# Gates applied to expert rows as they leave their slot; the end adds token row and both expert rows with identity matmuls

## What was changed

The gates of a tile are spread to one value per expert (`G8`, 8 floats per token) and stored behind the token's row in `xrow`, whose rows grow from 2048 to 2080 bytes. The slot's gather brings them along; VectorE picks the value of the slot's expert (`gsl`). VectorE adds the bias in PSUM, and ScalarE writes `YB` with the gate as its scale. At the end TensorE adds the token row and the two expert rows in PSUM by matmuls with the identity, VectorE takes mean and variance from PSUM with `bn_stats`, and the normed halves are read from PSUM.

```diff
+XROW = 1040
+XROWF = XROW // 2
...
-    xrow = nc.dram_tensor("xrow", [2048, 1024], BF16, kind="Internal").ap()
+    xrow = nc.dram_tensor("xrow", [2048, XROWF], F32, kind="Internal").ap()
...
-        XG = [BIG[:, 55296 + i * 1024:55296 + (i + 1) * 1024] for i in range(10)]
+        XG = [BIG[:, 55296 + i * XROW:55296 + (i + 1) * XROW] for i in range(10)]
...
-        gate = sb("gate", 2 * NT, F32)
+        gate = sb("gate", 2, F32)
+        G8 = sb("G8", 64, F32)
...
+        CP = [[PA[:, 0:512], PA[:, 512:1024]], [PB[:, 0:512], PB[:, 512:1024]], [PC[:, :], PD[:, :]]]
...
+            def gate_row(t):
+                e.wait_ge(s["v_g8"], t + 1)
+                e.dma_start(out=xrow[cs(t), 512:XROWF],
+                            in_=G8[:, cs(t % 8, 8)]).then_inc(s["d_g8"], 16)
...
-                    e.dma_start(out=xrow[cs(t - 1), :], in_=xpt[:, cs(t - 1, 1024)]).then_inc(s["d_xr"], 16)
+                    e.dma_start(out=xrow[cs(t - 1), 0:512], in_=xpt[:, cs(t - 1, 1024)].bitcast(F32)).then_inc(s["d_xr"], 16)
+                if t > 1:
+                    gate_row(t - 2)
+            gate_row(NT - 3)
...
             preload(e, 1, WROW, wot)
             e.wait_ge(s["v_xp"], NT - 1)
-            e.dma_start(out=xrow[cs(NT - 2), :], in_=xpt[:, cs(NT - 2, 1024)]).then_inc(s["d_xr"], 16)
+            e.dma_start(out=xrow[cs(NT - 2), 0:512], in_=xpt[:, cs(NT - 2, 1024)].bitcast(F32)).then_inc(s["d_xr"], 16)
             e.wait_ge(s["v_xp"], NT)
-            e.dma_start(out=xrow[cs(NT - 1), :], in_=xpt[:, cs(NT - 1, 1024)]).then_inc(s["d_xr"], 16)
+            e.dma_start(out=xrow[cs(NT - 1), 0:512], in_=xpt[:, cs(NT - 1, 1024)].bitcast(F32)).then_inc(s["d_xr"], 16)
             preload(e, 2, 0, wit)
             e.wait_ge(s["p_wo"], 2 * NT)
             preload(e, 2, WROW, wot)
+            for t in range(NT - 2, NT):
+                gate_row(t)
             for j in range(NS):
-                e.wait_ge(s["v_y"], j + 1)
+                e.wait_ge(s["a_y"], j + 1)
                 e.dma_start(out=yrow[cs(CHUNK[j]), :], in_=YB[j % 2]).then_inc(YSS[j % 2], 16)
...
             e.wait_ge(s["d_xr"], 16 * NT)
+            e.wait_ge(s["d_g8"], 16 * NT)
...
                         e.wait_ge(s["p_mxt"], ahead - 9)
+                        e.wait_ge(s["v_gsl"], ahead - 9)
...
-                    e.wait_ge(s["v_cr"], t - 3)
+                    e.wait_ge(s["p_c"], t - 3)
...
-                    e.wait_ge(s["v_y"], j)
+                    e.wait_ge(s["a_y"], j)
...
+            def add_x(t):
+                if t < 2:
+                    e.wait_ge(s["v_hb"], NS)
+                elif t == 2:
+                    e.wait_ge(s["a_y"], NS)
+                else:
+                    e.wait_ge(s["v_cx"], t - 2)
+                    e.wait_ge(s["a_cx"], t - 2)
+                for half in range(2):
+                    e.matmul(CP[t % 3][half], idbf[:, :], xpt[:, t * 1024 + half * 512:t * 1024 + half * 512 + 512],
+                             start=True, stop=False)
+
+            def add_y(t):
+                for k in range(2):
+                    e.wait_ge(s[f"d_yg{k}{t % 4}"], 16 * (t // 4 + 1))
+                    for half in range(2):
+                        i = e.matmul(CP[t % 3][half], idbf[:, :], YG[k][t % 4][:, cs(half, 512)],
+                                     start=False, stop=(k == 1))
+                i.then_inc(s["p_c"], 1)
+
+            add_x(0)
+            add_x(1)
+            for t in range(NT):
+                add_y(t)
+                if t + 2 < NT:
+                    add_x(t + 2)
...
+            def y_out(j):
+                e.wait_ge(s["v_gsl"], j + 1)
+                e.wait_ge(s["v_y"], j + 1)
+                if j >= 2:
+                    e.wait_ge(YSS[j % 2], 16 * (j // 2))
+                g = gsl[:, j % 4:j % 4 + 1]
+                e.activation(YB[j % 2][:, 0:512], PC[:, :], AF.Copy, scale=g)
+                e.activation(YB[j % 2][:, 512:1024], PD[:, :], AF.Copy, scale=g).then_inc(s["a_y"], 1)
+
             for j in range(NS):
                 e.wait_ge(s["v_hb"], j + 1)
                 if j >= 2:
@@ -932,29 +985,23 @@
                 if j > 0:
                     e.wait_ge(s["p_y"], j)
                 e.activation(HT, T0[:, :], AF.Copy).then_inc(s["a_ht"], 1)
-            def square_sum(t):
-                st = cst4[t % 3]
-                e.wait_ge(s["v_cr"], t + 1)
-                e.drain()
-                e.activation(S[:, 0:1024], CR[t % 3], AF.Square, accum_out=st[:, 1:2])
-                e.activation(st[:, 2:3], st[:, 0:1], AF.Square, scale=1.0 / 1024).then_inc(s["a_csq"], 1)
-
-            square_sum(0)
+                if j > 0:
+                    y_out(j - 1)
+            y_out(NS - 1)
...
             for t in range(NT):
                 st = cst4[t % 3]
                 e.wait_ge(s["v_cvar"], t + 1)
-                e.activation(st[:, 5:6], st[:, 4:5], AF.Ln, bias=epsv[:, 0:1])
-                e.drain()
-                e.activation(st[:, 6:7], st[:, 5:6], AF.Exp, scale=-0.5).then_inc(s["a_crs"], 1)
-                e.drain()
-                e.activation(st[:, 7:8], st[:, 3:4], AF.Copy, scale=st[:, 6:7])
+                e.activation(st[:, 15:16], st[:, 13:14], AF.Ln, bias=epsv[:, 0:1])
+                e.drain()
+                e.activation(st[:, 16:17], st[:, 15:16], AF.Exp, scale=-0.5).then_inc(s["a_crs"], 1)
+                e.drain()
+                e.activation(st[:, 17:18], st[:, 14:15], AF.Copy, scale=st[:, 16:17])
                 if t >= 3:
                     e.wait_ge(OOUT[t % 3], 16 * (t // 3))
                 e.drain()
-                e.activation(CO[t % 3][:, 0:512], CR[t % 3][:, 0:512], AF.Identity,
-                             bias=st[:, 7:8], scale=st[:, 6:7]).then_inc(s["a_cx"], 1)
-                if t + 1 < NT:
-                    square_sum(t + 1)
+                e.activation(CO[t % 3][:, 0:512], CP[t % 3][0], AF.Identity,
+                             bias=st[:, 17:18], scale=st[:, 16:17]).then_inc(s["a_cx"], 1)
...
-                e.tensor_scalar(gate[:, 2 * r:2 * r + 2], ex8[:, 0:2], sm[:, 1:2], None,
-                                ALU.mult, ALU.bypass)
+                e.tensor_scalar(gate[:, 0:2], ex8[:, 0:2], sm[:, 1:2], None, ALU.mult, ALU.bypass)
+                if r >= 8:
+                    e.wait_ge(s["d_g8"], 16 * (r - 7))
+                e.drain()
+                e.tensor_scalar(G8[:, cs(r % 8, 8)], Mk[:, 0:8], gate[:, 0:1], None, ALU.mult, ALU.bypass)
+                e.drain()
+                e.scalar_tensor_tensor(G8[:, cs(r % 8, 8)], Mk[:, 8:16], gate[:, 1:2], G8[:, cs(r % 8, 8)],
+                                       ALU.mult, ALU.add).then_inc(s["v_g8"], 1)
...
+                e.tensor_tensor(OH, ej[:, 1:NS + 1].unsqueeze(2).broadcast_to([128, NS, 8]),
+                                iota8.unsqueeze(1).broadcast_to([128, NS, 8]), ALU.is_equal)
...
+                if j >= 4:
+                    e.wait_ge(s["a_y"], j - 3)
+                e.scalar_tensor_tensor(cnt[:, :], XG[j % 10][:, 1024:XROW].bitcast(F32), 1.0, OH[:, CHUNK[j], :],
+                                       ALU.mult, ALU.mult, accum_out=gsl[:, j % 4:j % 4 + 1]).then_inc(s["v_gsl"], 1)
...
                 e.wait_ge(s["p_y"], j + 1)
-                if j >= 2:
-                    e.wait_ge(YSS[j % 2], 16 * (j // 2))
-                e.tensor_tensor(YB[j % 2][:, 0:512], PC[:, :], wout_of(j, 8192, 512), ALU.add)
-                e.tensor_tensor(YB[j % 2][:, 512:1024], PD[:, :], wout_of(j, 8704, 512),
-                                ALU.add).then_inc(s["v_y"], 1)
-            def combine(t):
+                e.tensor_tensor(PC[:, :], PC[:, :], wout_of(j, 8192, 512), ALU.add)
+                e.tensor_tensor(PD[:, :], PD[:, :], wout_of(j, 8704, 512), ALU.add).then_inc(s["v_y"], 1)
+
+            def stats(t):
                 st = cst4[t % 3]
+                e.wait_ge(s["p_c"], t + 1)
                 if t >= 3:
-                    e.wait_ge(s["v_cx"], t - 2)
                     e.wait_ge(s["a_cx"], t - 2)
-                e.wait_ge(s[f"d_yg0{t % 4}"], 16 * (t // 4 + 1))
-                e.scalar_tensor_tensor(CR[t % 3], YG[0][t % 4], gate[:, 2 * t:2 * t + 1],
-                                       xpt[:, cs(t, 1024)], ALU.mult, ALU.add)
-                e.wait_ge(s[f"d_yg1{t % 4}"], 16 * (t // 4 + 1))
-                e.drain()
-                e.scalar_tensor_tensor(CR[t % 3], YG[1][t % 4], gate[:, 2 * t + 1:2 * t + 2],
-                                       CR[t % 3], ALU.mult, ALU.add,
-                                       accum_out=st[:, 0:1]).then_inc(s["v_cr"], 1)
-
-            def variance(t):
-                st = cst4[t % 3]
-                e.wait_ge(s["v_cr"], t + 1)
-                e.tensor_scalar(st[:, 3:4], st[:, 0:1], -1.0 / 1024, None, ALU.mult, ALU.bypass)
-                e.wait_ge(s["a_csq"], t + 1)
-                e.scalar_tensor_tensor(st[:, 4:5], st[:, 1:2], 1.0 / 1024, st[:, 2:3],
```

(31 more changed lines are left out.)

## What the kernel has to compute

```python
logits = x2 @ router_w
probs = jax.nn.softmax(logits, axis=-1)
top_p, top_e = jax.lax.top_k(probs, K)          # K = 2, E = 8, D = H = 1024
...
h = h + jnp.where(m, jax.nn.gelu(xd @ w_in[e] + b_in[e]), 0.0)
...
y = y + jnp.where(m, h @ w_out[e] + b_out[e], 0.0)
...
y = y * sp[:, None]                              # sp: the gate of the row
out = jnp.zeros((T, Dm), x.dtype).at[st].add(y)
...
x = _layernorm(x + out)                          # over the 1024 features
```

## Where the time went without the edit

| what | value |
|---|---|
| the profiled execution's own time | 1138.72 us |
| its span, slowest core (core 1) | 1137.2 us (cores 1114.4 to 1137.2) |
| TensorE busy | 933.6 us (82%) |
| VectorE, ScalarE, GpSimd busy | 558.3, 436.4, 267.6 us |
| attention half, its last w_o group in the chain of waits | from 669.20 us |
| the slots: first w_in matmul, end of the last w_out group | 706.62 us, 1060.7 us |
| the end: first gather of expert rows, last normed half | 1065.14 us, 1133.6 us |
| DMA in 1080 to 1100 us | share 0.88, 287 GB/s |
| DMA in 1100 to 1137.2 us | share 0.67, 237 GB/s |
| TensorE in 1080 us to the end | no matmul |
| ScalarE, PSUM 128x512 to SBUF bf16 (L825) | 596 ns |
| VectorE, PSUM 128x512 plus SBUF to SBUF bf16 (L1324) | 692 ns |
| TensorE, 128x512 bf16 matmul at the granted clock near 0.5, from start to start | 0.43 us |

### Its profile

How to read it: one execution, slowest core, us unless ns; L and a number is a source line. 1 busy time by engine, 2 the same in 40 slices (tenths; PEclk the granted TensorE clock), 3 DMA queues, 4 the chain that set the end, 5 groups by cost and what they waited for, 6 DMA issues and landing times.

```text
span 1137.2 us, 18580 instructions; the slowest of 8 cores (1114.4 to 1137.2 us)
## 1 busy us (share of the span) xinstructions
PE 933.6 (82%) x5570; PEld 474.5 (42%) x5570; DVE 558.3 (49%) x1386; ACT 436.4 (38%) x865; POOL 267.6 (24%) x316
## 2 busy tenths in 40 slices
PE   4976999899999999999999962799969997996200
PEld 1432444444555455455545521355535553552100
DVE  1222766675556655665565554243324332341486
ACT  1212565554454554455444530222212221221276
POOL 6000221213201110111011114243324332221471
PEclk9996999999999999999999975899989998998755
DMA  9999999999999999971000656132792247119495
GB/s 137 171 179 173 121 133 119 138 122 126 125 129 115 129 128 127 125 98 29 29 6 25 189 200 212 47 94 75 227 375 71 69 136 308 48 38 320 133 298 210
DMA packets 49279, 157.28 MB, mean 138 GB/s; under 512 B 14304, under 2 KB 14560, under 8 KB 46624
## 3 DMA queue, kind: packets, MB, share of 16 engines
q0 software_dynamic: 34640, 110.43, 56.0%
q1 hardware_dynamic: 14544, 45.67, 12.1%
HBM read 342.98 MB, written 60.56 MB: 355 GB/s over the span
## 4 chain that ended last, share of the span: by engine, by line
PE 62%; DMA 12%; DVE 7%; issue 6%; ACT 5%; DVEq 3%; another core or an unknown queue 2%; ACTq 2%; POOL 1%; POOLq 0%; SPq 0%
PE PA L446 23%; PE PA L561 6%; DMA BIG<-wit,WORK 5%; PE PC L758 5%; PE PD L759 5%; DMA WORK<-x 4%; PE T L414 3%; PE PA L734 3%; PE PA L736 3%; PE PB L734 3%; PE PB L736 3%; DMA BIG<-wq 2%; DVEq L974 1%; PE T L440 1%
## 5 line engine op out<-in xcount | busy, mean ns | idle before, releaser
L446 PE MATMUL PA<-BIG,xptm 128*128 128x512 bf16 x1536 | 362.6, 386 | 30.6 <-DMA BIG<-wq 17.5
L446 PEld LDWEIGHTS PA<-BIG,xptm 128*128 128x128 bf16 x1536 | 148.5, 100 | 195.8 <-issue 44.7
L561 PE MATMUL PA<-BIG,WORK 128*128 128x512 bf16 x512 | 123.0, 385 | 0.0
L758 PE MATMUL PC<-BIG,WORK 128*128 128x512 bf16 x312 | 118.2, 379 | 1.4 <-ACT WORK L934 1.4
L759 PE MATMUL PD<-BIG,WORK 128*128 128x512 bf16 x312 | 118.2, 379 | 0.0
L930 ACT ACTIVATE WORK<-WORK 128x1024 bf16<-128x1024 f32 x39 | 41.2, 1057 | 181.4 <-DVE WORK L1310 169.8
L348 POOL TENSOR_SCALAR WORK<-iota_s,pk 128x128 bf16<-128x128 bf16 x32 | 19.6, 612 | 385.6 <-DVE pk L1126 384.7
L365 POOL DMA_INDIRECT BIG<-wot,WORK x39 | 38.6, 990 | 199.4 <-DVE WORK L1325 198.6
L734 PE MATMUL PA<-BIG,WORK 128*128 128x512 bf16 x160 | 64.6, 404 | 20.3 <-DMA BIG<-wit,WORK 20.3
L1324 DVE TENSOR_TENSOR WORK<-PC,BIG 128x512 bf16<-128x512 f32 x39 | 27.0, 692 | 86.5 <-PE PD L759 82.9
L934 ACT ACTIVATE WORK<-T 128x1024 bf16<-128x1024 bf16 x39 | 39.9, 1024 | 76.0 <-PE T L414 76.0
(11 more groups left out here) (219 smaller groups left out, 1576.9 us busy)
## 6 DMA issues: line engine op xcount, KB each, us to landing
wit<-win POOLq DMA_DIRECT2D x8, 2048.0 KB, 118.5
wot<-wout POOLq DMA_DIRECT2D x8, 2048.0 KB, 135.2
yrow<-WORK SPq DMA_DIRECT2D x39, 256.0 KB
out<-BIG SPq DMA_DIRECT2D x16, 512.0 KB
WORK<-x SPq DMA_DIRECT2D x15, 512.0 KB, 13.7
BIG<-wit SPq DMA_DIRECT2D x3, 2304.0 KB, 12.4
BIG<-wot SPq DMA_DIRECT2D x3, 2304.0 KB, 18.7
xptm<-xt POOLq DMA_DIRECT2D x16, 256.0 KB, 48.5
```

The source lines that it names most:

```text
L446: i = e.matmul(dst, x_chunk(n, c), W[:, base + cs(c, 512).start:base + cs(c, 512).stop], start=(c == 0), stop=(c == 7))
L561: i = e.matmul(PAH[half], ogT[:, cs(cc)], W3[:, cc * 1024 + half * 512:cc * 1024 + half * 512 + 512], start=(cc == 0), stop=(cc == 15))
L758: e.matmul(PC[:, :], hc, wout_of(j, c * 1024, 512), start=(c == 0), stop=(c == 7))
```

## Expected

The end was taken to bound itself, paced by a ring of program orders; 1141.3 + 27 (ring) + 7 (gate stores) + 1.3 (ScalarE) = 1176.6 us, lowered for a possible clock rise to 1172 us, range 1155 to 1183.

## Timing with the edit

The kernel now needs 2.4% more time.

The changed kernel takes 1166.32 us against 1140.44 us before, ratio 1.0236 with a 95% interval of 1.0191 to 1.0282: slower by some 26 us. The profiled execution took 1162.77 us, its span on the slowest core (again core 1) is 1160.9 us, 23.7 us longer than before.

What follows compares the result with a forecast made beforehand.

Steps and rivals of the forecast that it cites:

- a ring of program orders at the end: At the end, statistics, norm, token row and expert rows wait for one another in series: 5.6 us per tile, estimated.
- The ring's cost: At the end, some 14 turns at 5.6 us instead of 3.7 us each cost 27 us.
- the sum: Whole kernel: 1141.3 + 27 + 7 + 1.3 = 1176.6 us, with the forecast set a little below it.
- The case that the clock rises for good: At the end, TensorE's granted clock rises from 0.5 to full: a turn falls to 4.3 us, the time to 1159 us.
- The wait for the gate stores: Before the first slot, the token-row gather waits for gate stores queued behind the last weight preload: start 7 us later.
- The turn through ScalarE in the last slot: The last slot passes through ScalarE, two more readings of 596 ns: 1.3 us.
- That nothing changes within the slots: Within the slots, no cost: TensorE has some 4.3 us of other matmuls, the longer eviction needs about 3 us.

## Afterwards

### Why the prediction was right in its main step and wrong in others

**The main cause is a ring of program orders at the end, and it was foreseen.** VectorE norms a tile only after the statistics of the next, TensorE's token row waits for that norm, the expert rows stand behind the token row in TensorE's queue, and the next statistics wait for them. The profile after shows 5.87 us from norm to norm where 5.6 us were forecast; the stretch behind the last slot grew from 72.1 to 93.1 us on the slowest core, 21.1 of the 23.7 us that its span grew. With TensorE's expert rows moved ahead of the waiting token row, and nothing else touched, that stretch took 64.3 us and the kernel 1137.0 us, 29 us less than the changed kernel. With VectorE's two steps swapped instead, it took 67.6 us and 1139.9 us. Undoing the new end and keeping only the gate part gave 70.1 us and 1145.1 us. The volume of matmuls, the readings of PSUM and the supply of rows are the same in the first of these runs as in the changed kernel, so none of them is the cause. The granted clock did rise when the ring was opened, from 0.54 to 0.87, but turns at the lower level took 2.6 and 3.2 us there, against 5.87 in the ring.

**The ring's cost was sized well, and what the new end saves was left out.** Forecast were 27 us, 14 turns at 5.6 us instead of 3.7. Measured were 26.0 us on the slowest core: 13 turns from the norm of tile 0 to that of tile 13, 5.75 us each on average against 3.74 before. That the stretch behind the last slot grew by 21.1 us only has its reason ahead of the ring and behind it, two terms that the sum put at nothing. The first norm came 10.2 us after the first gather of expert rows instead of 14.4, as in VectorE's program only two tiles' statistics now stand ahead of it and no longer three tiles' additions; and the last two steps, in which no token row waits for a bank, took 3.5 us instead of 4.3. The parts of a turn: the norm from PSUM took 0.8 us (0.7 forecast), the six matmuls 2.7 us (2.8), the hand-overs 0.4 (0.3), the statistics 1.9 (1.8). In 3 turns the chain of waits has the token row's second matmul at 0.22 us, that is at the full clock of 2.4 GHz instead of 1.2 GHz, and these took 5.1 to 5.3 us from one set of statistics to the next. The case that the clock rises for good did not come; the granted clock was 0.54 over 1110 to 1150 us. The forecast of 1172 us was set below its own sum of 1176.6 us for the sake of that clock, so part of its nearness to the measured 1166 us is luck.

**The wait for the gate stores: the effect is there, its size and its reason were wrong.** Forecast were 7 us, because the store would stand in SyncE's queue behind the last w_out preload, which was taken to land about 21 us after its issue, near 705 us. From the slot table to the first gather it took 3.6 us longer on core 1. The size was off by the landing. The 21 us are the median of two preloads; this one took 17.9 us in the kernel before and landed at 701.6 us (in the changed kernel 17.2 us), and the DMA traffic from there to 705 us is that of the slots' own first gathers. With the 1.1 us from the store's landing to the gather, 701.6 us gives a first gather at 702.7 instead of 698.5 us, some 4 us and not 7, as an estimate. The reason was off too. Issued by ScalarE on its own queue, the 4 KB stores still took 12.1 us to land, the last one 0.1 to 0.3 us behind the w_out preload on every core, and the gap stayed at 5.0 to 7.2 us; issued by SyncE ahead of the w_out preload, the last store landed 0.3 to 0.6 us behind the w_in preload, and the gap fell to 1.2 us on all cores. So the store lands with the preload traffic that was handed to the DMA engines before it, whatever queue it is on, and order within SyncE's queue is not what delays it. The Trainium skill, "DMA: Bandwidth & Descriptors", section "Issuing engines are not separate DMA queues", says that the issuing engines feed the same 16 DMA engines; by that rule another issuing engine buys no separate bandwidth, and the 12.1 us agree. The same page, section "Queues, rings and completion order", says that each DMA engine takes turns between its queues packet by packet; taken by itself, that would let a 4 KB store alone on its queue pass 2304 KB, and here the 12.1 us do not agree. Why it is so late stays open. In none of these runs is the gain seen in the total: with the gap closed by 3.5 us the slowest core's slots took 4.6 us longer, and whether the gain is taken back there stays open.

**The turn through ScalarE in the last slot** was forecast at 1.3 us and measured 1.4 us (4.4 to 5.8 us from the last matmul to the first gather of expert rows). VectorE's two instructions that spread the gates over the experts were not in the sum: from the last gates to the slot table it takes 1.0 us more.

**That nothing changes within the slots** holds on the slowest core, 362.2 us before and 361.9 us after, and fails on six others. On cores 2 to 7 the stretch from first gather to first gather of expert rows was 345.6 to 350.7 us before and 351.1 to 359.5 us after (ScalarE's turn in the last slot is in it), and about as long (347.6 to 357.1) with the gate part alone. Those cores end earlier and don't set the time; the waits for w_in there are longer (18.2 to 22.1 us on core 5), but what makes the weights later was not tried.

**What the change would have brought without the ring:** with the ring opened the whole change gives 0.9971 of the time before (0.9942 to 1.0001), a gain that is not clear of noise. The new end then saves 8 us of its 72 on the slowest core, with a DMA share of 0.84, and the gate wait, ScalarE's turn and the spread of the gates take 6 us back by the profile of the changed kernel. In the profiled executions the spans are equal, 1137.3 us with the ring opened and 1137.2 us before.

### What to carry to other kernels

When three buffers turn between two engines, write down the order of each queue and follow one buffer round: a step that waits for a buffer holds all that stands behind it, even what needs no buffer. The work per tile (2.7 us each for VectorE, 0.8 + 1.9, and for TensorE) says nothing of the pace (5.9 us) as long as such a ring is closed. Put ready work ahead of the step that may wait, and check that neither engine's turn comes only after the other's next.

A small store that gates a large stage should be handed over before a bulk transfer, not beside it on another queue. Here that closed a gap of 3.2 to 5.4 us down to 1.2 us on every core, though the kernel's time did not show it.

### What the runs showed of the hardware

A small store lands with the bulk that was handed over before it. 4 KB behind a preload of 2304 KB landed 0.3 to 0.5 us after it on the same queue and 0.1 to 0.3 us after it on another engine's queue, on all eight cores, 9.2 to 13.2 us after their issue; with only the earlier preload ahead it took 3.2 to 6.0 us.

GpSimd's issue of a gather took 1218 ns on average at the end of the kernel before and 1335 ns with the old end and new gates, where VectorE adds two rows from SBUF, and 946 ns after, where VectorE reads PSUM (947 and 944 ns in the two runs with the ring opened); that alone is some 9 us of GpSimd's time over 32 gathers. The Trainium skill, "GPSIMD Engine Reference", section "Specifications", lists GpSimd's SBUF interfaces as shared with VectorE, with contention for instructions with two SBUF inputs; these rows agree.

The norm of 128x512 f32 took 556 ns from SBUF and 810 ns from PSUM on VectorE, while ScalarE's took 813 ns from SBUF and 777 ns from PSUM. The Trainium skill, "VectorE: DVE Perf Modes", section "Why PSUM operands drop a tier", says that a PSUM operand denies VectorE its mode with two read ports; the 810 ns agree in direction.

A reading by `bn_stats` of 128x512 f32 in PSUM took 0.69 us, two of them in a row 1.30 us, and `bn_aggr` 0.21 us.
